# Dividing by the softmax sums on GpSimd instead of VectorE in a fused decoder layer

## The diff under test

ScalarE copies the turned heads from PSUM into SBUF (`heads_out`, 17 of every 32 columns), into the first columns of the buffer `oT`. GpSimd raises the 16 sums to the power -1 and multiplies (`normalize`, now on GpSimd). TensorE waits for GpSimd's semaphore where it waited for the bank. On GpSimd the division of the cross attention stands in step 2 after `negate_max`, that of the self attention in step 4; both stand ahead of `keep_top` of that step.

```diff
--- before.py
+++ after.py
@@ -171,6 +171,8 @@
         ln_mv = [sb(f"ln_mv{n}", [T, 2]) for n in range(3)]
         ln_ve = [sb(f"ln_ve{n}", [T, 1]) for n in range(3)]
         ln_rs = [sb(f"ln_rs{n}", [T, 1]) for n in range(3)]
+
+        heads_tok = oT[0:T, 0:NH * HV]
 
         s_ps = [bank(f"s_ps{j}") for j in range(2)]
         t_ps = bank("t_ps")
@@ -205,6 +207,7 @@
         gate_split = sem("gate_split")
         silu_r1, silu_h, gated = sem("silu_r1"), sem("silu_h"), sem("gated")
         xo_ready = sem("xo_ready")
+        rden_ready, att_cross_ready, att_self_ready = sem("rden_ready"), sem("att_cross_ready"), sem("att_self_ready")
         dve_step = sem("dve_step")
         const_zero = sem("const_zero")
 
@@ -358,6 +361,19 @@
                         nc.gpsimd.tensor_tensor(gate_left[:, part, :], rest, gate_parts[:, part, :], ALU.subtract)\
                             .then_inc(gate_split, 1)
 
+            norms = [0]
+
+            def normalize(which, seq, use, ready):
+
+                norms[0] += 1
+                is_drained(pool, which, seq, use)
+                heads = heads_tok.rearrange("p (h v) -> p h v", h=NH)
+                nc.gpsimd.tensor_tensor(rden[:, :], heads[:, :, HD], minus_one[0:T, 0:1].to_broadcast([T, NH]), ALU.pow)\
+                    .then_inc(rden_ready, 1)
+                pool.wait_ge(rden_ready, norms[0])
+                nc.gpsimd.tensor_tensor(att[:, :].rearrange("p (h d) -> p h d", h=NH), heads[:, :, 0:HD],
+                                        rden[:, :].unsqueeze(2).to_broadcast([T, NH, HD]), ALU.mult).then_inc(ready, 1)
+
             def gate_hidden(C, e):
 
                 if e in (0, SILU_FIRST):
@@ -371,6 +387,10 @@
                 for s in range(PAIRS):
                     if B:
                         negate_max(B, s)
+                    if s == 2 and C:
+                        normalize("z", C, "co", att_cross_ready)
+                    if s == 4 and A:
+                        normalize("g1", A, "ao", att_self_ready)
                     if s == 0:
                         if C:
                             keep_top(C, PAIRS - 1)
@@ -461,6 +481,12 @@
                 which = f"g{g % 2}"
                 evacuate(which, A, f"pt{g}", [(pT_self[:, P * GROUP * g:P * GROUP * g + width], banks[which][0][0:T, 0:width])])
 
+            def heads_out(which, seq, use):
+
+                src = banks[which][0]
+                evacuate(which, seq, use, [(heads_tok.rearrange("p (h v) -> p h v", h=NH),
+                                            src[0:T, 0:NH * QUAD].rearrange("p (h v) -> p h v", h=NH)[:, :, 0:HV])])
+
             def up_out(C, e):
                 which = up_bank(e)
                 is_filled(act, which, C, f"up{e}")
@@ -538,6 +564,8 @@
                             probs_out(B, 0, 0)
                         if D_:
                             silu(D_, 1)
+                        if C:
+                            heads_out("z", C, "co")
                         if A:
                             self_exp(A, 0)
                             self_exp(A, 1)
@@ -613,9 +641,13 @@
                             probs_out(C, PAIRS - 1, 1)
                         if D_:
                             evacuate("y", D_, "wT", [(gateT[:, :], y_ps[0:NE, 0:T]), (partsT[:, :], y_ps[0:PARTS * NE, T:2 * T])])
-                    elif B:
-                        probs_out(B, s - 1, 0)
-                        probs_out(B, s - 1, 1)
+                    else:
+                        if B:
+                            probs_out(B, s - 1, 0)
+                        if s == 3 and A:
+                            heads_out("g1", A, "ao")
+                        if B:
+                            probs_out(B, s - 1, 1)
 
             steps(act, iteration)
 
@@ -681,15 +713,6 @@
                                         banks[which][0][:, 0:n * T].rearrange("p (n t) -> p n t", n=n),
                                         AX.X, ALU.max, negate=True).then_inc(nmax_self_ready, 1)
 
-            def normalize(which, seq, use):
-
-                src, _, _, drained = banks[which]
-                is_filled(dve, which, seq, use)
-                heads = src[0:T, 0:NH * QUAD].rearrange("p (h v) -> p h v", h=NH)
-                link(nc.vector.reciprocal(rden[:, :], heads[:, :, HD]))
-                nc.vector.tensor_tensor(att[:, :].rearrange("p (h d) -> p h d", h=NH), heads[:, :, 0:HD],
-                                        rden[:, :].unsqueeze(2).to_broadcast([T, NH, HD]), ALU.mult).then_inc(drained, 1)
-
             def residual_stats(n, which, seq, use, res, r, times=1.0):
 
                 src, uses, _, drained = banks[which]
@@ -734,8 +757,6 @@
                         if at == (1, 2) and A:
                             self_max(A, 0)
                             self_max(A, 1)
-                        if at == (2, 1) and C:
-                            normalize("z", C, "co")
                         if at == (2, 2) and A:
                             self_max(A, 2)
                             self_max(A, 3)
@@ -749,8 +770,6 @@
                             dve.wait_ge(w_in, W_IN)
                             dve.wait_ge(bvo_ready, 1)
                             nc.vector.tensor_tensor(bo_s[:, :], bo_s[:, :], z_ps[0:T, 0:D], ALU.add).then_inc(bo_ready, 1)
-                        if at == (4, 0) and A:
-                            normalize("g1", A, "ao")
                         if at == (4, 0) and D_:
                             wait(dve, out_done, D_.at(16, 0))
                             residual_stats(2, "y", D_, "y", x2[D_.par], xo, times=2.0)
@@ -1025,7 +1044,7 @@
                         if A:
                             self_scores(A, 1)
                         if C:
-                            is_drained(pe, "z", C, "co")
+                            pe.wait_ge(att_cross_ready, C.at(1, 1))
                             may_fill(pe, "g2", C, "coT")
                             turn(g2, att).then_inc(g2_filled, 1)
                     if s == 2:
@@ -1054,7 +1073,7 @@
                             pe.wait_ge(w_ffn_in, W_FFN_IN)
                             up(C, 0)
                         if A:
-                            is_drained(pe, "g1", A, "ao")
+                            pe.wait_ge(att_self_ready, A.at(1, 1))
                             may_fill(pe, "g0", A, "aoT")
                             turn(g0, att).then_inc(g0_filled, 1)
                     if s == 4:

```

## The computation

```python
def _L0_attn_ref(x, W_qkv, W_proj, b_proj):
    ...
    scores = jnp.einsum('bhqd,bhkd->bhqk', q, k) * scale
    scores = jnp.where(mask[None, None], scores, jnp.finfo(scores.dtype).min)
    attn = jax.nn.softmax(scores, axis=-1)
    out = jnp.einsum('bhqk,bhkd->bhqd', attn, v)
    out = jnp.transpose(out, (0, 2, 1, 3)).reshape(B, T, C)
    return jnp.einsum('btc,oc->bto', out, W_proj) + b_proj

def _L0_xattn_ref(x, knowledge_embeddings, Wq, bq, Wk, bk, Wv, bv, Wo, bo):
    ...
    scores = jnp.einsum('bhsd,bhnd->bhsn', Q, K) / SCALE
    topk_scores, topk_indices = jax.lax.top_k(scores, k)
    sparse_weights = jax.nn.softmax(topk_scores, axis=-1)
    ...
    context = jnp.einsum('bhsk,bhskd->bhsd', sparse_weights, sel_V)
    context = context.transpose(0, 2, 1, 3).reshape(B, S, D_MODEL)
    return context @ Wo.T + bo

def _L0_ffn_ref(x, rw1, rb1, rw2, rb2, ew1, eb1, ew2, eb2):
    ...
    logits = jax.nn.silu(t @ rw1 + rb1) @ rw2 + rb2
    vals, idx = jax.lax.top_k(logits, K)
    ...
    w = jax.nn.softmax(masked, axis=1)
    eh = jax.nn.silu(jnp.einsum('td,edh->teh', t, ew1) + eb1[None])
    eo = jnp.einsum('teh,ehd->ted', eh, ew2) + eb2[None]
    y = t + jnp.einsum('te,ted->td', w, eo)

x = _layernorm(x + self_attention(x))
x = _layernorm(x + cross_attention(x, ctx))
x = _layernorm(x + ffn(x))
```

## The kernel as it stood

| what | value |
|---|---|
| time, median of 3 | 1175.88 us (1165.78 to 1178.2) |
| the profiled execution's own time | 1172.42 us |
| its span | 1170.3 us |
| PE (TensorE) busy | 1069.5 us, 91% |
| DVE (VectorE) busy | 1026.3 us, 88% |
| ACT (ScalarE) busy | 800.2 us, 68% |
| POOL (GpSimd) busy | 461.6 us, 39% |
| chain that ended last | PE 49%, DVE 23%, ACT 14%, issue 8%, SPq 4%, DMA 2% |

### One profiled run, no edit

How to read it: one execution, slowest core, us unless ns; L and a number is a source line. 1 busy time by engine, 2 the same in 40 slices (tenths; PEclk the granted TensorE clock), 3 DMA queues, 4 the chain that set the end, 5 groups by cost and what they waited for, 6 DMA issues and landing times.

```text
span 1170.3 us, 24978 instructions
## 1 busy us (share of the span) xinstructions
PE 1069.5 (91%) x8452; PEld 860.0 (73%) x8452; DVE 1026.3 (88%) x3156; ACT 800.2 (68%) x1983; POOL 461.6 (39%) x710
## 2 busy tenths in 40 slices
PE   3768789999999999999999999999999999989797
PEld 3545477788778787778878787778778787777685
DVE  0299999999999999999999999998999999999510
ACT  2244569686877868686877768685877868685642
POOL 3022233534353634444352624344352634444233
PEclk7767789999999999999999999999999999999898
DMA  4043001010101001010101000010101001000000
GB/s 114 25 175 144 5 3 29 5 31 1 33 3 30 5 8 28 6 30 5 30 2 30 6 11 26 5 30 1 32 4 30 6 8 27 5 6 6 1 5 4
DMA packets 24078, 27.95 MB, mean 24 GB/s; under 512 B 14504, under 2 KB 20624, under 8 KB 23696
## 3 DMA queue, kind: packets, MB, share of 16 engines
q1 hardware_dynamic: 23504, 17.95, 5.7%
q10 hardware_dynamic: 448, 8.41, 1.7%
HBM read 20.83 MB, written 1.84 MB: 19 GB/s over the span
## 4 chain that ended last, share of the span: by engine, by line
PE 49%; DVE 23%; ACT 14%; issue 8%; SPq 4%; DMA 2%; DVEq 0%; ACTq 0%; POOLq 0%; POOL 0%
PE y_ps L847 16%; DVE topn L662 9%; DVE left L670 9%; PE g L775 8%; PE z_ps L775 8%; PE s_ps L775 5%; PE t_ps L833 5%; SPq L257 3%; ACT e_all L441 2%; PE g L817 2%; ACT e_left L433 2%; DVE top L656 2%; ACT hid L468 2%; DMA qd_self<-qk_s 2%; DVE left L666 2%
## 5 line engine op out<-in xcount | busy, mean ns | idle before, releaser
L670 DVE MATCH_REPLACE8 left<-topn,left 128x375 f32<-128x375 f32 x672 | 353.2, 533 | 0.0
L662 DVE MAX8 topn<-left 128x8 f32<-128x375 f32 x672 | 344.2, 539 | 3.8
L347 POOL TENSOR_TENSOR e_all<-e_all,e_left 128x375 f32<-128x375 f32 x224 | 216.6, 989 | 103.7 <-ACT e_left L433 103.5
L847 PE MATMUL y_ps<-ew_s,hid 128*112 128x256 f32 x1024 | 240.5, 385 | 0.0
L847 PEld LDWEIGHTS y_ps<-ew_s,hid 128*112 128x112 f32 x1024 | 177.0, 179 | 40.3 <-issue 4.1
L416 ACT ACTIVATE pT<-t_ps 125x384 f32<-125x384 f32 x224 | 113.1, 505 | 113.6 <-PE t_ps L833 111.9
L340 POOL TENSOR_TENSOR nmax<-top,minus_one 128x2 f32<-128x2 f32 x112 | 21.6, 193 | 372.8 <-DVE top L656 371.2
L833 PEld LDWEIGHTS t_ps<-ident,e_all 128*125 128x125 f32 x672 | 98.9, 194 | 73.2 <-issue 66.7
L366 POOL TENSOR_TENSOR hid<-hid,gate_bc 128x448 f32<-128x448 f32 x128 | 141.3, 1137 | 10.5 <-ACT gate_bc L416 10.5
L833 PE MATMUL t_ps<-ident,e_all 128*125 128x128 f32 x672 | 126.5, 299 | 19.0 <-ACT pT L416 17.9
L441 ACT ACTIVATE e_all<-s_ps,nmax 128x375 f32<-128x375 f32 x224 | 117.3, 586 | 26.8 <-DVE left L666 26.4
(11 more groups left out here) (128 smaller groups left out, 1444.0 us busy)
## 6 DMA issues: line engine op xcount, KB each, us to landing
ew_s<-in_ew ACTq DMA_DIRECT2D x2, 4096.0 KB
ctxT_s<-in_ctxT SPq DMA_DIRECT2D x16, 375.0 KB, 3.3
qd_self<-qk_s SPq DMA_DIRECT2D x128, 14.0 KB, 1.8
qd<-attT SPq DMA_DIRECT2D x128, 14.0 KB, 1.8
x0T<-in_xT SPq DMA_DIRECT2D x16, 112.0 KB, 2.1
x<-in_x SPq DMA_DIRECT2D x16, 112.0 KB, 2.2
out_x<-xo SPq DMA_DIRECT2D x16, 112.0 KB, 1.9
wqkv_s<-in_wqkv SPq DMA_DIRECT2D x1, 512.0 KB, 4.1
```

What stands on the lines that cost most here:

```text
L347: nc.gpsimd.tensor_tensor(e_all[p][:, j, :], e_all[p][:, j, :], e_left[:, j, :], ALU.subtract)\
L662: found[j] = step(nc.vector.max(topn[:, j, :], left[p][:, j, :]))
L670: ins = nc.vector.match_replace(left[p][:, j, :], topn[:, j, :], left[p][:, j, :], LOWEST)
L847: last = nc.tensor.matmul(y_ps[0:T, 0:D], hid[:, e, c, :], ew2_s[:, e, c, :], start=False, stop=(e == NE - 1 and c == HC - 1))
```

## Measured

Run time went up by 1.3%.

The changed kernel takes 1189.47 us (median of 4, 1186.21 to 1191.16), the kernel before 1175.0 us beside it. The ratio is 1.0133, with a 95% interval of 1.0071 to 1.0194: slower by 1.3%; the medians are 14.5 us apart.

What follows compares the result with a forecast made beforehand. VectorE and TensorE, both nearly full, were taken to bound the steady part. Per sequence, about 0.8 us arriving less 0.5 us lost gave net 0.3 us, about 5 us, to 1171 us; predicted 1170 us, range 1154 to 1218 us.

Steps and rivals of the forecast that it cites:

- both VectorE and TensorE are nearly full, and neither alone sets the pace: Steady part: of 744 us VectorE is busy 725.8 and TensorE 724.2, each idle some 1.6 us per sequence.
- about 0.8 of VectorE's 1.3 us per sequence arrives: Both attentions: moving reciprocal and product frees VectorE 1.3 us per sequence, of which about 0.8 us shortens the sequence.
- the copy ahead of x2T costs 0.5 us per sequence: ScalarE's second copy, of about 0.5 us, precedes the x2T copy TensorE already awaits; 0.5 us per sequence lost.
- up to 2.5 us of power stay hidden: Self attention: TensorE turns the result about 3.5 us after GpSimd could start, so up to about 2.5 us is hidden.
- only the steady part counts: The sum took a net gain of 0.3 us per sequence, about 5 us, with no term for filling or emptying.
- the power would cost 0.55 to 8.8 us, and 1250 us would follow at over 6 us: GpSimd's 16-column power: at full price per column TensorE waits about 2.5 us per attention, 80 us in all.

## Looking back

### Why the direction was wrong and the range right

The kernel became 1.3% slower, 1175.0 to 1189.5 us. The forecast was 1170 us, slightly faster, in a range of 1154 to 1218 us that holds the time, with a chance of 0.31 for slower by over 1%. The range held by its width: it was drawn around the price of the power, and most of the lost time appeared where the forecast had no term.

**The main cause** is the duration of GpSimd's power over the 16 softmax sums: 2.91 us where VectorE's reciprocal took 0.25 us. With 15 of the 16 powers left out in both divisions, and the copy, the handover and the product kept, the kernel took 1175.7 us, 13.8 us less than the change and level with before (ratio 0.9983, 0.9950 to 1.0016, where the change has 1.0133, 1.0071 to 1.0194). That the power's length is the cause is shown by this; by which way it costs this much is shown in part only, as told below.

**That both VectorE and TensorE are nearly full, and neither alone sets the pace: right.** With both divisions left out, and only ScalarE's copies in their place, the kernel took 1172.5 us against 1176.6 us before (ratio 0.9975, 0.9944 to 1.0006). An undisturbed sequence fell from 65.24 to 64.66 us, and the chain then ran 61% through TensorE and 8% through VectorE, where it had been 49% and 23%.

**That about 0.8 of VectorE's 1.3 us per sequence arrives: too much.** At most 0.58 us arrived, in the shortest sequences, and in the change itself 0.08 us (65.16 us). Where VectorE's time is taken off also counts. Before, TensorE waited 0.18 us for VectorE's product at the cross attention's turn in most undisturbed sequences. With the self attention's division alone moved to GpSimd this wait stayed, and the shortest sequence took 65.23 us, as before.

**That the copy ahead of x2T costs 0.5 us per sequence: wrong.** TensorE's wait for x2T is 0.31 us after as before, and with both copies in place and the powers shortened to one column the shortest sequence is 0.58 us below that of before. The copies took 0.38 and 0.40 us. TensorE's load ahead of that product, after:

```profile
564.02 0.97 PEld L794 LDWEIGHTS z_ps<-x2T,rw_s 128*128 128x128 f32 x8 [0.31 <-ACT x2T L436]
```

**That up to 2.5 us of power stay hidden: this step failed first.** It was worked out from the self attention alone, where TensorE does come late: after the change GpSimd's product ends at 566.27 us there and the turn starts at 566.79 us. So about 3.4 us of power would have stayed hidden there, more than was reckoned. The cross attention has no such room. The division there starts only behind `negate_max`, at 543.74 us, and TensorE waits 0.29 us for it. (The lines are ScalarE's copy, GpSimd's work and TensorE's turn.)

```profile
541.60 0.38 ACT L436 ACTIVATE oT<-z_ps 112x272 f32<-112x272 f32 x1
...
543.60 0.19 POOL L343 TENSOR_TENSOR nmax<-top,minus_one 128x2 f32<-128x2 f32 x1 [1.96 <-DVE top L688]
...
543.74 2.92 POOL L371 TENSOR_TENSOR rden<-oT,minus_one 112x16 f32<-112x16 f32 x1
...
546.74 0.62 POOL L374 TENSOR_TENSOR att<-oT,rden 112x256 f32<-112x256 f32 x1
...
547.41 0.41 PE L810 MATMUL g<-ident,att 112*128 112x112 f32 x2 [0.29 <-POOL att L374]
```

That wait took back what the lighter VectorE gave: 65.15 us per sequence with the cross attention's power whole, 64.66 us with it cut. The order on GpSimd has a share in it: the copy ends at 541.98 us, but GpSimd stands idle until 543.60 us for the maxima that `negate_max` needs, and only then starts the division. A division placed ahead of `negate_max` could have started some 1.7 us earlier, which is more than the wait (an estimate from these lines; no run has it).

**That only the steady part counts: the step that was missing.** The sum had no term for the filling and the emptying, where little other work hides a latency. In the filling the trace of the change has waits of TensorE for GpSimd of 4.19 and 4.14 us (first two sequences; 0.81 and 1.18 us for VectorE before). The first router result comes at 182.3 us, against 178.4 us before and 179.9 us with one power in both, so the 15 powers account for 2.4 of the 3.9 us. With the self attention's division alone on GpSimd the kernel took 1183.4 us (ratio 1.0071, 1.0037 to 1.0106), with the cross attention's alone 1173.3 us (0.9976, 0.9945 to 1.0007). The filling, where the self attention's latency is exposed, fits that order: the two traces differ by 7.3 us, and by 7.5 us up to the first router result, though the mean granted clock differs there too (0.76 against 0.80). In the emptying TensorE waits 1.00 us for GpSimd (not at all before), but a loss is not shown: from the 14th router result to the end the change took 141.3 us, before 138.2 us, and the kernel with one power in both, without that wait, 145.4 us.

**That the power would cost 0.55 to 8.8 us, and 1250 us would follow at over 6 us: the bounds held.** The size was 2.91 us, about 0.4 us above what was reckoned as hidden, and what that cost was accordingly small in undisturbed sequences, 0.45 us at the cross attention's turn.

**What is not settled.** The largest part of the loss in the trace, 12.1 of 19.1 us, lies between the first and the 14th router result, and there in four sequences with a stretch of TensorE at the lower clock level, worth 3.6 to 5.9 us each (68.8 to 71.1 us per sequence against 65.2 us). Before had one such sequence, and the traces of the six other kernels had none to two. The forecast had no term for this. It was not shown that the change causes these stretches, and the mean granted clock alone does not explain the time: three runs of the change had 0.944 to 0.947 and took 1186.2 to 1190.0 us, where twelve runs of before with 0.944 to 0.947 took 1177.6 to 1181.7 us. Nor was it shown why the two powers cost more together: with all of the change kept, the self attention's whole power alone cost 3.4 us, the cross attention's alone -1.2 us, and both 13.8 us (by the ratios some 6.5, 1.2 and 17.6 us). The change was timed in 4 runs only, so how large this surplus is, is uncertain too.

By the Trainium skill, GPSIMD Engine Reference, section Engine selection, elementwise work belongs on VectorE, as GpSimd takes about twice as long for operations with two inputs, and GpSimd can't read PSUM. This trace has the product at 0.62 us on GpSimd against 0.42 us on VectorE, 1.5 times and not twice; the power against the reciprocal is 12 times (2.91 against 0.25 us). The copy by ScalarE is what the second point asks for, and was cheap here.

### What to carry to other kernels

Work moved off a full engine is worth what the next full engine leaves, here 0.58 of 1.3 us per sequence; the share of the chain, 49% for TensorE against 23% for VectorE, was a hint of that. Look first for the places where the one waits for the other: moving the self attention's division, for which TensorE did not wait in the steady part, shortened no sequence. Before an operation goes to a slower engine, price it at its own width, and check every place where it stands for the time between its earliest start and its first reader: one of two places here had 0.5 us to spare and the other was short by 0.3 us. In a short pipeline add the latency once for each place in the filling where nothing hides it: here 2.4 us went with the longer power. And when a change is small, compare many runs and not two traces, as single sequences here differ by up to 6 us through the clock alone.

### What the runs showed of the hardware

GpSimd's power takes longer with more columns: 0.55 us for 112x1 and 2.91 us for 112x16, about 0.16 us for each further column if it grows evenly (two widths were measured), where its addition takes 0.725 us for 112x256.

TensorE's clock fell in the busiest part of the kernel, between the first and the 14th router result, and always at the same place of the sequence: 14 times in the eight traces, four of them in the change and one before. In the change the mean granted clock was 1.00 from 320 to 332 us and 0.61 from 332 to 345 us; before, 1.00 from 773 to 785 us and 0.66 from 785 to 795 us. Each of the 14 times TensorE had just waited 0.5 to 1.5 us for the transfer that feeds the self attention's scores, amid products over 24 and 32 rows. TensorE's timeline of the change and, in the next fence, of before:

```profile
330.53 0.37 PE L794 MATMUL y_ps<-partsT,picks 24*128 24x112 bf16 x4
332.35 1.52 PE L794 MATMUL g<-qk_s,qd_self 32*128 32x112 f32 x16 [1.46 <-DMA qd_self<-qk_s]
...
338.92 6.00 PE L866 MATMUL y_ps<-ew_s,hid 128*112 128x256 f32 x16
```

```profile
782.93 1.33 PE L775 MATMUL g<-qk_s,qd_self 32*128 32x112 f32 x16 [0.66 <-DMA qd_self<-qk_s]
```

The 16 products took 6.00 us there and 3.71 us at the full clock (at 540.10 us of the same trace). In other sequences the same wait passed without a fall: ones of 0.83 us at 194.00 us and of 1.02 us at 325.06 us of the trace before. So the place is shown, and what decides it there is not.
